# Layer 1 of a graph network on one Trainium2 core: the group maximum from a row of logits read back from DRAM

## What was changed

The transposes and the `hotl` pass are deleted. The sync engine stores each group's 512 logits to DRAM, reads them back as one row on all 128 partitions, and VectorE multiplies them with `hotT` and takes the maximum over the row. The one-hot matrix `hot` is made five steps later, in a ring of four; the rows of node numbers are asked for eight groups ahead; the later stages move up by one step, and the sums and spread maxima have PSUM banks of their own.

```diff
@@ -58,7 +58,6 @@
 SLABS = -(-NT // P)
 RING1 = 12
 SOON = 4
-TRIO = 3
 AW0 = D + HEADS
 AW1 = D + 1
 TW = D + 2
@@ -1132,12 +1131,13 @@
         iota_j = sb("iota_j", [P, P, GT], bf16)
         row_loc = sb("row_loc1", [P, SOON, GE], bf16)
 
-        hot = sb("hot1", [P, RING1, P, GT], bf16)
+        hot = sb("hot1", [P, SOON, P, GT], bf16)
         prod = sb("prod1", [P, GE])
+        own = sb("own1", [P, GE])
+        row_l = sb("row_logit", [P, SOON, GE])
         cosb = sb("cosb", [P, SOON, GT])
         logit = sb("logit", [P, RING1, GT])
-        hotl = sb("hotl", [P, TRIO, GE])
-        hotw = sb("hotw", [P, TRIO, GE])
+        hotw = sb("hotw", [P, SOON, GE])
         gmax = sb("gmax", [P, 1])
         top = mem["top"]
         newtop = sb("newtop", [P, RING1])
@@ -1146,9 +1146,8 @@
         below = sb("below", [P, SOON, GT])
         wgt = sb("wgt", [P, SOON, GT])
         Q_ps = [PS[:, 512 * k:512 * k + GE] for k in range(SOON)]
-        L_ps = [PS[:, 512 * k:512 * k + GE] for k in (4, 5)]
-        S_ps = [PS[:, 512 * k:512 * k + AW1] for k in (6, 7)]
-        E_ps = [PS[:, 512 * k + 256:512 * k + 256 + GT] for k in (6, 7)]
+        S_ps = [PS[:, 512 * k:512 * k + AW1] for k in (4, 5)]
+        E_ps = [PS[:, 512 * k:512 * k + GT] for k in (6, 7)]
 
         s_idx = sem("s_idx1")
         s_gat = [sem(f"s_gat1_{k}") for k in range(RING1)]
@@ -1160,8 +1159,9 @@
         s_q = sem("s_q1")
         s_prod = sem("s_prod1")
         s_logit = sem("s_logit")
-        s_hotl = sem("s_hotl")
-        s_L = sem("s_L")
+        s_lout = [sem(f"s_lout_{k}") for k in range(SOON)]
+        s_lrow = [sem(f"s_lrow_{k}") for k in range(SOON)]
+        s_own = sem("s_own")
         s_gmax = sem("s_gmax")
         s_newtop = sem("s_newtop")
         s_fall = sem("s_fall")
@@ -1177,7 +1177,24 @@
 
         @block.sync
         def _(sp):
-            rows_of_groups(sp, SOON, row_loc, s_hotT, s_row, dram)
+            for g in range(SOON):
+                sp.dma_start(row_loc[:, g, :], dram["loc_rows"][g:g + 1, :].broadcast_to((P, GE))).then_inc(s_row[g], 16)
+
+            def step(i, u, t):
+                k = u % SOON
+                turns = RING1 // SOON
+                if inside(i - 1):
+                    v = (u - 1) % SOON
+                    sp.wait_ge(s_lout[v], 16 * (turns * t + (u - 1) // SOON + 1))
+                    sp.dma_start(row_l[:, v, :], dram["logit_rows"][v:v + 1, :].broadcast_to((P, GE))).then_inc(s_lrow[v], 16)
+                if inside(i):
+                    sp.wait_ge(s_logit, i + 1)
+                    sp.dma_start(dram["logit_rows"][k:k + 1, :].rearrange("o (p j) -> (o p) j", j=GT),
+                                 logit[:, u, :]).then_inc(s_lout[k], 16)
+                if inside(i + 2 * SOON):
+                    need(sp, s_hotT, i + SOON + 1)
+                    sp.dma_start(row_loc[:, k, :], dram["loc_rows"][ds(i + 2 * SOON, 1), :].broadcast_to((P, GE))).then_inc(s_row[k], 16)
+            walk(sp, step, RING1, first=-4, drain=1)
 
         @block.gpsimd
         def _(pool):
@@ -1206,25 +1223,20 @@
                     nc.scalar.activation(logit[:, u, :], cosb[:, u % SOON, :], ACT.Identity,
                                          bias=cb[:, 1:2]).then_inc(s_logit, 1)
                     indices(i + RING1, u)
-                if inside(i - 7):
-                    k = (u - 7) % SOON
-                    act.wait_ge(s_below, i - 6)
+                if inside(i - 6):
+                    k = (u - 6) % SOON
+                    act.wait_ge(s_below, i - 5)
                     nc.scalar.activation(wgt[:, k, :], below[:, k, :], ACT.Exp).then_inc(s_wgt, 1)
-                if inside(i - 1):
-                    act.wait_ge(s_logit, i)
-                    act.wait_ge(s_hot, i)
-                    need(act, s_L, i - TRIO)
-                    scaled(hotl[:, (u - 1) % TRIO, :], (u - 1) % RING1,
-                           logit[:, (u - 1) % RING1, :]).then_inc(s_hotl, 1)
-                if inside(i - 7):
-                    act.wait_ge(s_wgt, i - 6)
-                    need(act, s_sum, i - 6 - TRIO)
-                    scaled(hotw[:, (u - 7) % TRIO, :], (u - 7) % RING1, wgt[:, k, :]).then_inc(s_hotw, 1)
-                if inside(i - 5):
-                    act.wait_ge(s_fall, i - 4)
-                    nc.scalar.activation(corr[:, (u - 5) % RING1:(u - 5) % RING1 + 1],
-                                         fall[:, (u - 5) % SOON:(u - 5) % SOON + 1], ACT.Exp).then_inc(s_corr, 1)
-            walk(act, step, RING1, first=0, drain=7)
+                if inside(i - 4):
+                    act.wait_ge(s_fall, i - 3)
+                    nc.scalar.activation(corr[:, (u - 4) % RING1:(u - 4) % RING1 + 1],
+                                         fall[:, (u - 4) % SOON:(u - 4) % SOON + 1], ACT.Exp).then_inc(s_corr, 1)
+                if inside(i - 6):
+                    act.wait_ge(s_wgt, i - 5)
+                    act.wait_ge(s_hot, i - 5)
+                    need(act, s_sum, i - 5 - SOON)
+                    scaled(hotw[:, k, :], k, wgt[:, k, :]).then_inc(s_hotw, 1)
+            walk(act, step, RING1, first=0, drain=6)
 
         @block.tensor
         def _(pe):
@@ -1240,32 +1252,23 @@
                                                 q_sb[:, ds(blk, 1), :].rearrange("p o f -> p (o f)"),
                                                 start=True, stop=True)
                     last.then_inc(s_q, 1)
-                if inside(i - 2):
-                    pe.wait_ge(s_hotl, i - 1)
-                    need(pe, s_gmax, i - 3)
-                    for j in range(GT):
-                        last = nc.tensor.transpose(L_ps[u % 2][:, j * P:(j + 1) * P],
-                                                   hotl[:, (u - 2) % TRIO, j * P:(j + 1) * P], ident[:, :])
-                    last.then_inc(s_L, 1)
-                if inside(i - 5):
-                    n = (u - 5) % RING1
-                    pe.wait_ge(s_newtop, i - 4)
-                    need(pe, s_below, i - 6)
-                    need(pe, s_acc, i - 9)
+                if inside(i - 4):
+                    n = (u - 4) % RING1
+                    pe.wait_ge(s_newtop, i - 3)
+                    need(pe, s_below, i - 5)
                     for j in range(GT):
                         last = nc.tensor.matmul(E_ps[u % 2][:, j:j + 1], hotT[:, n, j * P:(j + 1) * P],
                                                 newtop[:, n:n + 1], start=True, stop=True)
                     last.then_inc(s_E, 1)
-                if inside(i - 8):
-                    pe.wait_ge(s_hotw, i - 7)
-                    need(pe, s_below, min(i - 6, GROUPS) if isinstance(i, int) else i - 6)
-                    need(pe, s_acc, i - 9)
+                if inside(i - 7):
+                    pe.wait_ge(s_hotw, i - 6)
+                    need(pe, s_acc, i - 8)
                     for j in range(GT):
-                        last = nc.tensor.matmul(S_ps[u % 2], hotw[:, (u - 8) % TRIO, j * P:(j + 1) * P],
-                                                G[:, (u - 8) % RING1, j, 0:AW1],
+                        last = nc.tensor.matmul(S_ps[(u - 7) % 2], hotw[:, (u - 7) % SOON, j * P:(j + 1) * P],
+                                                G[:, (u - 7) % RING1, j, 0:AW1],
                                                 start=(j == 0), stop=(j == GT - 1))
                     last.then_inc(s_sum, 1)
-            walk(pe, step, RING1, first=-3, drain=8)
+            walk(pe, step, RING1, first=-3, drain=7)
 
         @block.vector
         def _(dve):
@@ -1274,29 +1277,32 @@
             dve.wait_ge(s_locb, 2)
 
             def step(i, u, t):
-                if inside(i - 4):
-                    blk = block_of(dve, blkid, i - 4)
-                    w = (u - 4) % RING1
-                    v = (u - 4) % SOON
+                if inside(i - 3):
+                    blk = block_of(dve, blkid, i - 3)
+                    w, v = (u - 3) % RING1, (u - 3) % SOON
                     old, new = top[:, ds(blk, 1)], newtop[:, w:w + 1]
-                if inside(i - 10):
-                    n = (u - 10) % RING1
-                    blk10 = block_of(dve, blkid, i - 10)
-                    dve.wait_ge(s_sum, i - 9)
-                    dve.wait_ge(s_corr, i - 9)
-                    need(dve, s_acc, i - 10)
-                    rows = acc[:, ds(blk10 * AW1, AW1)]
-                    nc.vector.scalar_tensor_tensor(rows, rows, corr[:, n:n + 1], S_ps[u % 2],
+                if inside(i - 9):
+                    n = (u - 9) % RING1
+                    blk9 = block_of(dve, blkid, i - 9)
+                    dve.wait_ge(s_sum, i - 8)
+                    dve.wait_ge(s_corr, i - 8)
+                    need(dve, s_acc, i - 9)
+                    rows = acc[:, ds(blk9 * AW1, AW1)]
+                    nc.vector.scalar_tensor_tensor(rows, rows, corr[:, n:n + 1], S_ps[(u - 9) % 2],
```

(53 more changed lines are left out.)

## What the kernel has to compute

```python
# layer 1 over 206,250 edges and 6,250 nodes, 128 features
norm = jnp.linalg.norm(x, axis=1)
alpha = jnp.sum(x[row] * x[col], axis=1) / (norm[row] * norm[col])
alpha = alpha * beta[0]
amax = jax.ops.segment_max(alpha, row, num_segments=num_nodes)
alpha = jnp.exp(alpha - amax[row])
denom = jax.ops.segment_sum(alpha, row, num_segments=num_nodes)
alpha = alpha / denom[row]
out = jax.ops.segment_sum(alpha[:, None] * x[col], row, num_segments=num_nodes)
```

## Baseline

| | before |
|---|---|
| median of 3 runs | 5824.74 us (5820.06 to 5826.27) |
| the profiled execution's own time | 5825.54 us |
| its span | 5823.7 us |
| busy, share of the span: TensorE, VectorE, ScalarE, GpSimd | 69%, 66%, 37%, 71% |
| gathers of layer 1, first and last start | 3434.3 us, 5753.5 us |
| DMA engines busy in layer 1, tenths by slices | 4, and 7 in the last |

### Its profile

One profiled execution on the slowest core, in us unless ns is written; L12 is line 12 of the kernel. 1 busy time (PEld: TensorE's weight loads), 2 busy tenths in 40 slices (PEclk: granted clock), 3 DMA queues, 4 the chain that ended last, 5 costly groups with the idle time before them and its releaser, 6 DMA issues. The chain is left out here.

```text
span 5823.7 us, 107802 instructions
## 1 busy us (share of the span) xinstructions
PE 4042.4 (69%) x24373; PEld 3680.2 (63%) x24374; DVE 3837.1 (66%) x11507; ACT 2161.0 (37%) x8114; POOL 4153.3 (71%) x4084
## 2 busy tenths in 40 slices
PE   5887865666666666666666327777877777777776
PEld 2776755555555665556555227777777777777775
DVE  8998946666666666666666665656656566565654
ACT  4988850000000000000000025655556555565553
POOL 0788877777777777777777237777777777777773
PEclk7988866666766666666766557888888888898886
DMA  1000004444444444444445533333333333333347
GB/s 43 15 18 18 18 5 130 126 126 126 128 126 126 127 126 126 126 126 127 126 127 117 47 60 79 80 79 80 80 79 80 80 80 80 78 80 80 80 76 55
DMA packets 321927, 507.42 MB, mean 87 GB/s; under 512 B 92152, under 2 KB 232050, under 8 KB 321654
## 3 DMA queue, kind: packets, MB, share of 16 engines
q0 software_dynamic: 159168, 361.59, 28.5%
q1 hardware_dynamic: 160650, 139.33, 9.4%
q10 hardware_dynamic: 1836, 4.03, 0.3%
HBM read 486.20 MB, written 15.20 MB: 86 GB/s over the span
## 5 line engine op out<-in xcount | busy, mean ns | idle before, releaser
L829 POOL DMA_INDIRECT h_rows<-h_table,idx_ring x1824 | 1750.7, 960 | 753.6 <-issue 527.5
L829 POOL DMA_INDIRECT kv_rows<-kv_table,idx_ring x1824 | 1807.9, 991 | 556.3 <-issue 554.8
L949 PE MATMUL psum<-q_sb,hotT 128*128 x3648 | 755.3, 371 | 705.4 <-DVE prod L982 694.3
L949 PEld LDWEIGHTS psum<-q_sb,hotT 128*128 128x128 f32 x3648 | 644.2, 266 | 828.0 <-issue 828.0
L959 PE MATMUL psum<-vx,hot 128*128 128x136 f32 x3648 | 857.1, 407 | 129.8 <-DVE hot L1000 68.3
L929 ACT ACTIVATE vx<-clip 128x32 f32<-128x32 f32 x456 | 104.5, 229 | 2248.9 <-DVE clip L1006 2248.9
L959 PEld LDWEIGHTS psum<-vx,hot 128*128 128x128 f32 x3648 | 764.8, 300 | 177.6 <-issue 171.7
L982 DVE TENSOR_TENSOR prod<-psum,kv_rows 128x512 f32<-128x512 f32 x456 | 315.1, 691 | 725.2 <-DMA kv_rows<-kv_table,idx_ring 725.1
L388 POOL DMA_INDIRECT sorted_edges<-stage,addr x414 | 584.0, 1411 | 274.5 <-ACT stage L538 148.6
L1238 PE MATMUL psum<-q_sb,acc 128*128 x3648 | 597.4, 317 | 237.0 <-DVE acc L1328 236.1
L1238 PEld LDWEIGHTS psum<-q_sb,acc 128*128 128x128 f32 x3648 | 546.0, 229 | 260.2 <-issue 259.7
(11 more groups left out here) (203 smaller groups left out, 5822.7 us busy)
## 6 DMA issues: line engine op xcount, KB each, us to landing
row_loc<-loc_rows SPq DMA_DIRECT2D x912, 128.0 KB, 3.2
kv_rows<-kv_table,idx_ring POOLq DMA_INDIRECT x1824
h_rows<-h_table,idx_ring POOLq DMA_INDIRECT x1824
sorted_edges<-stage,addr POOLq DMA_INDIRECT x414, 2.3
kv_table<-kv SPq DMA_DIRECT2D x21, 256.0 KB, 2.1
h_table<-acc SPq DMA_DIRECT2D x1, 3185.0 KB, 19.0
out<-q_sb SPq DMA_DIRECT2D x2, 1536.0 KB
h_sb<-h_now SPq DMA_DIRECT2D x21, 128.0 KB, 2.0
```

The costliest lines, as they stand in the source:

```text
L829: pool.indirect_dma_start(out=G[:, u, j, :], out_offset=None, in_=table, in_offset=bass.IndirectOffsetOnAxis(ap=idx[:, u, j:j + 1], axis=0 ...
L949: last = nc.tensor.matmul(Q_ps[k][:, j * P:(j + 1) * P], hotT[:, k, j * P:(j + 1) * P], q_sb[:, ds(blk, 1), :].rearrange("p o f -> p (o f) ...
```

## Timing with the edit

Slower: a run takes 8.6% more time than it did.

The changed kernel takes 6327.03 us, median of 8 runs (6315.71 to 6331.44), against 5823.69 us (5817.43 to 5828.87) for the kernel before. The ratio is 1.0863, with a 95% interval of 1.0851 to 1.0875: 503 us slower, and outside the predicted range.

The account below looks back on a forecast made before the run. The prediction took GpSimd's gathers in layer 1 as the bound. 5825 - 28 for returned waits + 18 for DMA traffic + 18 for stretched gathers, with a few us for VectorE falling behind, gave 5840 us, range 5790 to 5915 us.

Parts of the forecast that it names:

- GpSimd set the pace before: In layer 1 a group's four gathers take GpSimd 5.06 us, and 1345 gathers fill the stretch's 1,700 us.
- what TensorE and ScalarE lose returns little: In layer 1 other engines' losses count only where GpSimd waits for them: 34.4 us for TensorE's sums.
- 25 to 30 us of waits for sums would return: In layer 1, deleting the transposes and the `hotl` pass returns 25 to 30 of GpSimd's 34.4 us of waits.
- VectorE would stay "just under 5.06" with a step of 4.95 us: VectorE's layer 1 step, about 4.75 us, loses a wait, gains the multiply, and stays under GpSimd's 5.06 us.
- The multiply was sized by the reduction, 0.68 us: The new multiply in VectorE's layer 1 step was estimated at the reduction's 0.68 us.
- 0.5 us of waiting for TensorE's sums was taken off: In VectorE's layer 1 step, 0.5 us of waiting for TensorE's sums (167.8 us) should go.
- the new DMA traffic costs 15 to 20 us, at the end alone: In layer 1's last groups the DMA engines are full; some 20 groups at about 1 us each cost 15 to 20 us.
- where room was forecast: In mid-layer the DMA queues have room for each group's extra 256 KB read and 128 stored pieces.
- The round trip is hidden as forecast: The logits' trip through DRAM has three groups' time, 15 us, and is hidden.
- gathers would be stretched by about 10 ns: One more VectorE pass over SBUF may add 10 ns to each of 1,824 gathers, about 18 us.

## Review

### Why the prediction was wrong

**The main cause of the 503 us is VectorE's own step in layer 1, and in it above all the new multiply.** With the multiply alone taken out of the changed kernel it took 5905 us instead of 6327, so 422 of the 503 us hang on it. With VectorE maxima over PSUM of about the same total length in its place (1.11 us against 1.03) it took 6301 us: the length of the step is the cost, not what the pass does to other engines. A step is an engine's work on one group; one step in twelve, at the turn of the loop, is much longer, and the others are called ordinary here. VectorE's ordinary step went from mostly 4.2 to 4.6 us to 5.5 to 6.1 us, above the 5.06 us that GpSimd needs for a group's four gathers.

**That GpSimd set the pace before, and that what TensorE and ScalarE lose returns little:** right. The 1824 transposes and the 1824 `hotl` passes are gone, ScalarE's busy time fell from 2161 to 1646 us, and the kernel is slower. The forecast that 25 to 30 us of waits for sums would return didn't come true at all: GpSimd waits longer for them than before (182 us against 26 between 4000 and 5700 us), because the sums now hang on a slower VectorE.

**That VectorE would stay "just under 5.06" with a step of 4.95 us:** this is the step that failed. It measured 6.17 us between 4000 and 5700 us. Against the 4.76 us before, without the waits for gathers, VectorE is busy 1.12 us longer in each step (4.22 instead of 3.11) and idle 0.25 us longer at its head (1.91 instead of 1.65), where the forecast had 0.2 us in all. Four terms were wrong; together they are the 1.22 us between forecast and measurement.

- The multiply was sized by the reduction, 0.68 us; it took 1.03, 0.35 more. It reads the one-hot matrix with a stride of 128 floats. Read in order, with the wrong logits at its edges, it took 685 ns and the kernel 6122 us, so the stride costs some 200 us. The Trainium skill, in "SBUF — State Buffer", section "Door 1: The DMA port swizzle", describes 16-byte lines in SBUF and a penalty for each access that crosses to a new one; the two durations agree with that in direction.
- 0.5 us of waiting for TensorE's sums was taken off, as the profile puts 167.8 us of idle time down to it. That was not to be had. The step has idle time at its head in any case: of the ordinary steps before, the 168 with no wait named had 1.20 us there in the median, and the 139 with a wait for sums 1.13; in the changed kernel, where no sum is waited for, it is mostly 1.4 to 1.5. So the wait for sums ran beside a pause that stays. In this place the code reads two block numbers into registers for the next step.
- The order of the small operations was overlooked, and the idle time at the head grew by 0.25 us a step. The last operation now waits for the one right before it, where a pass of half a microsecond stood between them. With a long pass moved back between them the changed kernel took 6233 us, 94 less, and the idle time at the head was 1.66 us in the mean, as in the kernel before. That the reading of block numbers is what this pass hides fits the timeline, but wasn't tested by itself.
- The pass that makes the one-hot matrix `hotT` was put at its old length. It went from 510 to 633 ns, 0.12 us a step or some 55 us. It goes with the multiply: with PSUM maxima in the multiply's place it took 487 ns, with the multiply in order 543, with the trip left out and the multiply kept 631. But in the kernel before with the multiply added it took 485, so the multiply alone isn't enough, and the cause stays open.

**That the new DMA traffic costs 15 to 20 us, at the end alone:** too small, and not at the end alone. With the store and the read-back left out and the multiply kept, the kernel took 6231 us, 96 less. Some 45 of these lie in mid-layer (6.07 us a group against 6.17), where room was forecast, and there all in the one step of twelve at the loop turn (9.55 us on average without the trip, 10.90 with it). Some 10 lie ahead of the layer and come from no edit, and the other 40 or so at its end. The round trip is hidden as forecast until the last groups: VectorE waited for a row of logits 7 times, 45.4 us in all, and every one of these waits ended between 6148 and 6253 us, with the DMA engines 0.79 busy over 6120 to 6280 us.

**That gathers would be stretched by about 10 ns:** right that they are, wrong in size: from 960 to 1080 ns on average. Without the trip through DRAM they stayed at 1080, with the multiply left out they were 969, and with passes over PSUM in its place 959. So the multiply does it. This would have cost GpSimd 4 x 0.12 us a group; it is hidden behind VectorE, as the run with PSUM passes shows.

The parts don't add up, since the engines take over from each other: the multiply added to the kernel before costs 167 us, taken from the changed kernel it returns 422. Before, VectorE had 0.31 us a group to spare, and the first part of any addition went into that. What stays open: of the 338 us between the kernel before with the multiply (5989) and the changed kernel, the runs price the trip through DRAM at 96 and the order at 94. The rest goes with a slower `hotT` pass (633 ns against 485) and a longer step at the loop turn (9.8 us and more against 8.2 to 9.0), whose causes weren't separated.

### What to carry to other kernels

Give each engine a step length from its timeline, start of a step to start of the next where it waits for nothing, and compare the sum with the pace of the bound: an engine busy for 61% of the stretch had 0.31 us of 5.06 to spare, and a pass of 1.03 us made it the bound. Don't subtract a named wait from a step unless a step without it is seen to be shorter; it may run beside a pause that stays. Price a strided pass by a strided row, and lay the operands out so that it reads in order where that can be done.

### What the runs showed of the hardware

- A VectorE multiply of 512 floats with both operands in SBUF takes 1030 ns with one of them at a stride of 512 bytes, 685 ns with both in order.
- Of the changed kernel's gathers, those that GpSimd starts while this multiply runs take 0.94 to 1.76 us, the median 1.45, against a median of 0.94 for the rest. Two maxima over PSUM of about the same total length leave the gathers at 959 ns on average. In the kernel before with the multiply added, the median of the gathers started in it is only 0.98 us and the longest 1.78. The Trainium skill, in "SBUF — State Buffer", section "Who interferes with whom", says that a VectorE instruction with two SBUF inputs contends with a GpSimd instruction that reads SBUF; the trace agrees, and the in-order multiply, also with two SBUF inputs, does it less (986 ns on average against 1080).
- TensorE lost a seventh of layer 1's matmuls with the transposes and still got busier. Between 4000 and 5700 us it was busy for 1378 us instead of 1319. These are the rows of that stretch, of the kernel before and of the changed one (us; busy time and count of TensorE, its weight load, VectorE, ScalarE, GpSimd; TensorE's clock, DMA share, GB/s):

```profile
4000.00:5700.00 1700.00, 1319.06 (x9402) 1261.22 (x9401) 1040.47 (x5361) 997.22 (x4023) 1290.41 (x1345) 0.84 0.40 79
```

```profile
4000.00:5700.00 1700.00, 1378.18 (x6611) 1295.05 (x6610) 1164.56 (x4678) 508.19 (x2200) 1188.88 (x1103) 0.59 0.64 108
```

The granted clock was 0.59 of full speed there, 0.84 in the kernel before: most of the time at the lower of its levels, 1.2 GHz, instead of 2.4. TensorE sits idle there ahead of the spread maxima, waiting for VectorE, but no longer than it did ahead of the transposes before. The changed kernel's line, then that of the kernel before:

```profile
L1260 PE MATMUL psum<-newtop,acc 128*128 128x1 f32 x2205 | 441.9, 322 | 225.5 <-DVE below L1297 222.1
```

```profile
L1247 PE MATMUL psum<-ident,hotl 128*128 128x128 f32 x1344 | 243.5, 311 | 334.9 <-DVE gmax L1299 333.1
```

So these runs leave open why the clock fell. In the changed kernel without the multiply it was 0.70. In the changed kernel, and in every variant of it that keeps the multiply or puts PSUM maxima in its place, VectorE's steps begin with at most 121 us of waits for TensorE in 1700 us, none in the changed kernel itself. So the clock isn't what bounds it; no run changed the clock alone.
